# Routed layer kernel: scatters split by pick, numerators and low weight halves on GpSimd, shared addition ahead of the row split

## The edit

The two operations of the numerator leave VectorE for GpSimd, and the addition of the two is cut into halves; the first waits until both has been made, and the second half waits for the first half of gated. The low halves of an expert's weights leave VectorE too. ScalarE scales stage in place in one more pass, and GpSimd subtracts the high half in two operations of 512 columns. GpSimd's order in a step is now: numerators of c, scatters of pick 1 of chunk c-2, row fields and scatters of pick 0 of chunk c-1, low halves of expert c-1. The semaphore of the low halves counts two for each expert, and SyncE's and TensorE's waits on it are doubled. On VectorE the shared addition goes ahead of the row split.

```diff
--- before.py
+++ after.py
@@ -218,6 +218,7 @@
         decay_done = sem("decay_done")
         prep = sem("prep")
         w_high = sem("w_high")
+        w_scaled = sem("w_scaled")
         w_low = sem("w_low")
         ids_made = sem("ids_made")
         pad_made = sem("pad_made")
@@ -322,7 +323,7 @@
                 src = xT[:, bass.ds(c.half, 1), c.par * CH:c.par * CH + CH + 1]
                 sp.dma_start(xt[c.par][:, :], src.rearrange("p a n -> p (a n)")).then_inc(xt_in[c.par], 16)
                 if not first:
-                    sp.wait_ge(w_low, c.n - 1)
+                    sp.wait_ge(w_low, c.n * 2 - 2)
                 sp.dma_start(stage[c.par][:, :],
                              w_rt[bass.ds(c.n, 1), :, :].rearrange("a p n -> (a p) n")).then_inc(stage_in[c.par], 16)
 
@@ -552,7 +553,7 @@
             pe.wait_ge(slote_done, CHUNKS)
             pe.wait_ge(x1t_done, CHUNKS)
             pe.wait_ge(hid_done, CHUNKS * SF)
-            pe.wait_ge(w_low, E)
+            pe.wait_ge(w_low, 2 * E)
             pe.wait_ge(table_ready, 1)
             words = expert_words(0)
             e = {}
@@ -620,6 +621,8 @@
                 act.wait_ge(stage_in[c.par], c.half * 16 + 16)
                 nc.scalar.activation(rt_w[:, bass.ds(c.n, 1), 0, :].rearrange("p a n -> p (a n)"), stage[c.par][:, :],
                                      ACT.Copy, scale=SW).then_inc(w_high, 1)
+                act.wait_ge(w_high, c.n + 1)
+                nc.scalar.activation(stage[c.par][:, :], stage[c.par][:, :], ACT.Copy, scale=SW).then_inc(w_scaled, 1)
 
             def normalise(c):
                 act.wait_ge(norm_done, c.n * 2 + 2)
@@ -786,15 +789,6 @@
                     dve.wait_ge(sums_carried, c.half + 1)
                 v.tensor_tensor_scan(S[:, 2, 1:CH + 1], expd[:, 1, 0, :], expd[:, 0, 0, :], S[:, 2, 0:1], ALU.mult, ALU.add).then_inc(q_done, 1)
 
-            def numerator_a(c):
-                dve.wait_ge(p_done, c.n + 1)
-                v.tensor_tensor(ap_[:, :], expd[:, 0, 1, :], state[c.par][:, 1, 0:CH], ALU.mult).then_inc(ap_done, 1)
-
-            def numerator_b(c):
-                dve.wait_ge(ap_done, c.n + 1)
-                dve.wait_ge(bv_done, c.n + 1)
-                v.tensor_tensor(num[:, :], ap_[:, :], bv[:, :], ALU.add).then_inc(num_done, 1)
-
             def old_part(c):
                 dve.wait_ge(q_done, c.n + 1)
                 v.tensor_tensor(aq[:, :], state[c.par][:, 2, 0:CH], expd[:, 0, 1, :], ALU.mult).then_inc(aq_done, 1)
@@ -816,10 +810,9 @@
                 for i in range(2):
                     half = slice(i * CH // 2, (i + 1) * CH // 2)
                     v.reciprocal(inverse[:, half], both[:, half]).then_inc(inverse_done, 1)
-                    if i == 0:
-                        dve.wait_ge(num_done, c.n + 1)
-                    elif q is not None:
+                    if i == 1 and q is not None:
                         choose_max(q)
+                    dve.wait_ge(num_done, c.n * 2 + i + 1)
                     dve.wait_ge(inverse_done, c.n * 2 + i + 1)
                     v.tensor_tensor(gated[:, half], num[:, half], inverse[:, half], ALU.mult).then_inc(gated_done, 1)
 
@@ -886,13 +879,6 @@
                     dve.wait_ge(high_done, c.n * 2 + i + 1)
                     v.scalar_tensor_tensor(out=rows_h[c.par][:, half, C:2 * C], in0=x, scalar=SX, in1=rows_h[c.par][:, half, 0:C],
                                            op0=ALU.mult, op1=ALU.subtract).then_inc(rows_done, 1)
-
-            def low_weights(c):
-
-                high, low = (rt_w[:, bass.ds(c.n, 1), s, :].rearrange("p a n -> p (a n)") for s in range(2))
-                dve.wait_ge(w_high, c.n + 1)
-                v.scalar_tensor_tensor(out=low, in0=stage[c.par][:, :], scalar=SW, in1=high,
-                                       op0=ALU.mult, op1=ALU.subtract).then_inc(w_low, 1)
 
             def take_logits(c):
                 dve.wait_ge(logit_ready, c.n + 1)
@@ -1006,9 +992,7 @@
                     if q is not None:
                         scan_p(c)
                     denominators(c)
-                    numerator_a(c)
                     join(c)
-                    numerator_b(c)
                     gated_out(c, q)
                 elif q is not None:
                     choose_max(q)
@@ -1036,11 +1020,10 @@
                 if q is not None and isinstance(q.n, int) and q.n == CHUNKS - 1:
                     keep_counts(1, CHUNKS)
                     late_units()
-                if c is not None:
-                    low_weights(c)
-                    split_rows(c)
                 if q is not None:
                     add_shared(q)
+                if c is not None:
+                    split_rows(c)
 
             def low_shared():
 
@@ -1257,6 +1240,28 @@
 
                 g_.tensor_tensor(waiter[:, :], zeros[:, :], zeros[:, :], ALU.add)
 
+            def numerators(c):
+
+                pool.wait_ge(p_done, c.n + 1)
+                pool.wait_ge(bv_done, c.n + 1)
+                pool.wait_ge(both_done, c.n + 1)
+                g_.tensor_tensor(ap_[:, :], expd[:, 0, 1, :], state[c.par][:, 1, 0:CH], ALU.mult).then_inc(ap_done, 1)
+                pool.wait_ge(ap_done, c.n + 1)
+                for i in range(2):
+                    half = slice(i * CH // 2, (i + 1) * CH // 2)
+                    if i == 1:
+                        pool.wait_ge(gated_done, c.n * 2 + 1)
+                    g_.tensor_tensor(num[:, half], ap_[:, half], bv[:, half], ALU.add).then_inc(num_done, 1)
+
+            def low_weights(c):
+
+                high, low = (rt_w[:, bass.ds(c.n, 1), s, :].rearrange("p a n -> p (a n)") for s in range(2))
+                pool.wait_ge(w_high, c.n + 1)
+                pool.wait_ge(w_scaled, c.n + 1)
+                for i in range(2):
+                    half = slice(i * FF, (i + 1) * FF)
+                    g_.tensor_tensor(low[:, half], stage[c.par][:, half], high[:, half], ALU.subtract).then_inc(w_low, 1)
+
             def row_fields(c):
 
                 field = rows[c.par][:, :, C:ROW]
@@ -1265,31 +1270,41 @@
                 g_.tensor_copy(field[:, :, 0], row_ids[:, bass.ds(c.n * TILES, TILES), 0]).then_inc(ids_done, 1)
                 g_.tensor_copy(field[:, :, 1], top_f[:, 0, :]).then_inc(ids_done, 1)
 
-            def scatter(c):
-
-                pool.wait_ge(ids_done, c.n * 2 + 2)
-                pool.wait_ge(mixrow_done, c.n * 2 + 2)
-                pool.wait_ge(slot_done, c.n + 1)
-                hold_wait()
-                for k in range(TOP_K):
-                    for t in range(TILES):
-                        g_.indirect_dma_start(sorted_x, bass.IndirectOffsetOnAxis(ap=slot[c.par][:, k, t:t + 1].bitcast(U32), axis=0),
-                                              rows[c.par][:, t, :], None).then_inc(scattered[c.par], 16)
-
-            def step(q):
-                row_fields(q)
-                scatter(q)
+            def scatter(c, k):
+
+                if k == 0:
+                    pool.wait_ge(ids_done, c.n * 2 + 2)
+                    pool.wait_ge(mixrow_done, c.n * 2 + 2)
+                    pool.wait_ge(slot_done, c.n + 1)
+                    hold_wait()
+                for t in range(TILES):
+                    g_.indirect_dma_start(sorted_x, bass.IndirectOffsetOnAxis(ap=slot[c.par][:, k, t:t + 1].bitcast(U32), axis=0),
+                                          rows[c.par][:, t, :], None).then_inc(scattered[c.par], 16)
+
+            def step(c, q, p):
+                if c is not None:
+                    numerators(c)
+                if p is not None:
+                    scatter(p, 1)
+                if q is not None:
+                    row_fields(q)
+                    scatter(q, 0)
+                    low_weights(q)
 
             pool.wait_ge(consts_in, 48)
             g_.memset(zeros[:, :], 0).then_inc(ids_made, 1)
             pool.wait_ge(ids_made, 1)
             g_.memset(pad[:, :, 0:C], 0.0).then_inc(pad_made, 1)
             g_.memset(pad[:, :, C:ROW], float(TOKENS * TOP_K)).then_inc(pad_made, 1)
-            step(Chunk(0, 0))
-            step(Chunk(0, 1))
-            with pool.Fori(1, CHUNKS // 2) as h:
-                step(Chunk(h, 0))
-                step(Chunk(h, 1))
+            step(Chunk(0, 0), None, None)
+            step(Chunk(0, 1), Chunk(0, 0), None)
+            step(Chunk(1, 0), Chunk(0, 1), Chunk(0, 0))
+            step(Chunk(1, 1), Chunk(1, 0), Chunk(0, 1))
+            with pool.Fori(2, CHUNKS // 2) as h:
+                step(Chunk(h, 0), Chunk(h - 1, 1), Chunk(h - 1, 0))
+                step(Chunk(h, 1), Chunk(h, 0), Chunk(h - 1, 1))
+            step(None, Chunk(CHUNKS // 2 - 1, 1), Chunk(CHUNKS // 2 - 1, 0))
+            scatter(Chunk(CHUNKS // 2 - 1, 1), 1)
 
             def put_results(n):
```

## The computation

```python
# layer 1: RWKV attention
xk = x*time_mix_k + xx*(1-time_mix_k)        # xx: x moved by one token; xv, xr alike
k, v, r = xk @ W_key, xv @ W_value, xr @ W_receptance
def step(carry, kv_t):                       # over the 1024 tokens of a sequence
    p, q, o = carry
    no = maximum(o, u + kt); A = exp(o - no); Bc = exp(u + kt - no)
    y = (A*p + Bc*vt) / (A*q + Bc)
    no2 = maximum(w + o, kt); A2 = exp(w + o - no2); B2 = exp(kt - no2)
    return (A2*p + B2*vt, A2*q + B2, no2), y
x = layernorm(x + (sigmoid(r) * wkv) @ W_output)
# layer 2: 2 shared experts and 2 of 8 routed experts, hidden width 512
raw = x @ centroids.T
top_idx = top_k(sigmoid(raw + routing_bias), 2)
top_w = softmax(gathered sigmoid(raw))
shared = gelu(x @ Wfc_sh) @ Wproj_sh         # summed over the 2 shared experts
routed = sum over the 2 picks of top_w * gelu(x @ Wfc_r[e]) @ Wproj_r[e]
out = layernorm(x + shared + routed)
```

## The kernel as it stood

| what | value |
|---|---|
| median of 3 runs | 381.07 us |
| profiled execution | 382.74 us |
| its span in the trace | 380.9 us |
| TensorE matmul busy | 312.8 us (82%) |
| VectorE busy | 311.5 us (82%) |
| ScalarE busy | 217.0 us (57%) |
| GpSimd busy | 163.3 us (43%) |
| chain that ended last | DVE 48%, PE 37%, issue 6%, ACT 4%, DMA 3% |
| xt loads issued, middle of the first stage | at 77.04, 101.10, 124.85, 148.60 us |

### Profiler output for the unedited kernel

One profiled execution on the slowest core, in us unless ns is written; L12 is line 12 of the kernel. 1 busy time (PEld: TensorE's weight loads), 2 busy tenths in 40 slices (PEclk: granted clock), 3 DMA queues, 4 the chain that ended last, 5 costly groups with the idle time before them and its releaser, 6 DMA issues.

```text
span 380.9 us, 9109 instructions
## 1 busy us (share of the span) xinstructions
PE 312.8 (82%) x2792; PEld 239.2 (63%) x2792; DVE 311.5 (82%) x979; ACT 217.0 (57%) x404; POOL 163.3 (43%) x173
## 2 busy tenths in 40 slices
PE   3656989899898998988784979999999999962940
PEld 1242674675646757466572769999899999961410
DVE  2899899999999999998898069888788888850796
ACT  1606548566485674857736237767676777740071
POOL 0000007237073370724607158777677677771000
PEclk9975899999999999999997799999999999995885
DMA  7302002031120310200101547433423331106724
GB/s 236 109 0 84 2 28 93 22 91 51 30 91 21 85 55 28 91 21 17 44 1 54 119 106 146 106 75 107 108 72 96 79 73 51 46 21 189 251 85 138
DMA packets 29545, 29.72 MB, mean 78 GB/s; under 512 B 4396, under 2 KB 25133, under 8 KB 29376
## 3 DMA queue, kind: packets, MB, share of 16 engines
q1 hardware_dynamic: 24960, 20.66, 20.2%
q0 software_dynamic: 4544, 8.54, 6.8%
HBM read 17.34 MB, written 12.75 MB: 79 GB/s over the span
## 4 chain that ended last, share of the span: by engine, by line
DVE 48%; PE 37%; issue 6%; ACT 4%; DMA 3%; DVEq 0%; POOLq 0%; SPq 0%; POOL 0%; ACTq 0%
PE ps L544 14%; PE ps L528 13%; DVE inverse L818 7%; DVE state L787 3%; DVE state L778 3%; PE ps L439 2%; DVE state L759 2%; PE ps L513 2%; PE ps L581 2%; DVE bst L874 2%; ACT x L627 2%; DVE both L810 1%; DVE aq L800 1%; DVE bst L1227 1%; DVE gated L824 1%
## 5 line engine op out<-in xcount | busy, mean ns | idle before, releaser
L1299 POOL DMA_INDIRECT routed_y<-ys,unit_id x78 | 82.1, 1052 | 29.4 <-issue 24.9
L1276 POOL DMA_INDIRECT sorted_x<-rows,slot x64 | 70.3, 1099 | 18.6 <-issue 18.6
L439 PEld LDWEIGHTS ps<-sh_raw,hid 128*128 128x128 f32 x512 | 67.0, 196 | 17.8 <-issue 7.2
L439 PE MATMUL ps<-sh_raw,hid 128*128 128x128 f32 x512 | 69.2, 282 | 5.7 <-ACT hid L648 5.7
L648 ACT ACTIVATE hid<-ps 128x512 f32<-128x512 f32 x64 | 37.4, 596 | 40.3 <-PE ps L430 40.2
L528 PE MATMUL ps<-ux,rt_w 128*128 128x256 f16 x468 | 57.5, 273 | 0.8 <-ACT ux L701 0.8
L544 PE MATMUL ps<-rt_w,hid_h 128*128 x624 | 57.0, 219 | 0.3 <-DVE hid_l L1194 0.2
L1194 DVE SCALAR_TENSOR_TENSOR hid_l<-hid,hid_h 128x512 f16<-128x512 f32 x78 | 54.3, 697 | 2.7
L544 PE MATMUL ps<-rt_w,hid_l 128*128 x312 | 54.4, 219 | 0.0
L430 PE MATMUL ps<-x1t,sh_w 128*128 128x512 f16 x192 | 52.5, 390 | 0.0
L544 PEld LDWEIGHTS ps<-rt_w,hid_h 128*128 128x128 f16 x624 | 49.6, 98 | 1.9 <-issue 0.6
(11 more groups left out here) (155 smaller groups left out, 495.5 us busy)
## 6 DMA issues: line engine op xcount, KB each, us to landing
xs<-sorted_x SPq DMA_DIRECT2D x39, 132.0 KB, 2.3
stage<-in_w_rt SPq DMA_DIRECT2D x8, 512.0 KB, 3.4
rt_w<-routed_y SPq DMA_DIRECT2D x8, 512.0 KB, 7.3
xt<-in_xT SPq DMA_DIRECT2D x8, 256.5 KB, 3.1
out<-base SPq DMA_DIRECT2D x8, 256.0 KB, 2.5
routed_y<-ys,unit_id POOLq DMA_INDIRECT x78, 2.4
sorted_x<-pad SPq DMA_DIRECT2D x9, 132.0 KB
sh_raw<-in_w_sh SPq DMA_DIRECT2D x1, 1024.0 KB, 6.3
```

Source lines behind the costliest of these rows:

```text
L439: mm = nc.tensor.matmul(Y[:, t * C:(t + 1) * C], HID[f % 4][:, t * P:(t + 1) * P], sh_raw[:, 1, f * P:(f + 1) * P], start=(f == 0 and t == ...
L1276: g_.indirect_dma_start(sorted_x, bass.IndirectOffsetOnAxis(ap=slot[c.par][:, k, t:t + 1].bitcast(U32), axis=0), rows[c.par][:, t, :], Non ...
L1299: g_.indirect_dma_start(routed_y, bass.IndirectOffsetOnAxis(ap=unit_id[:, n % MR, k:k + 1].bitcast(U32), axis=0), ys[n % YR][:, k, :], Non ...
```

## On the chip

Run time went up by 19.2%.

The kernel after takes 454.58 us (median of 4 runs, 454.24 to 455.46) against 380.98 us (median of 4 runs of the kernel before): 73.6 us slower, ratio 1.192, 95% interval 1.188 to 1.196. The forecast was slower, 436 us with a range of 418 to 450 us. The direction came as forecast; the time lies 4.6 us above the range.

What follows compares the result with a forecast made beforehand. VectorE sets a first-stage step of 23.7 us, but after the change SyncE's queue order makes five steps wait for xt. Sum: 381 + 55 - 4 + 5 = 437 us; predicted 436 us, range 418 to 450 us.

Steps and rivals of the forecast that it cites:

- The main cause: First stage, SyncE's queue: late low halves hold stage and the next xt load; 11 us a step in five steps, 55 us.
- The chain from the scatters to the keys: Steps c = 1 to 5: waiter at 129.35, scatters end 135.4, subtractions 137.9, xt lands about 142, wanted at 129.79.
- the keys' matmuls at full clock: First stage, after xt lands at about 142: keys come at 144 instead of 131.6; a lower clock was named only as possible.
- The numerators: First stage, VectorE: moving them away takes 0.9 us off the 11.9 us delay in each waiting step.
- The gain in the steps that do not wait: First stage, the other three steps, which load no xt: 1.4 us gained in each, 4 us in all.
- The entry to the second stage: Last low halves come behind four scatters and hold the second stage's first matmul by about 5 us.
- a forecast of 56 us: Whole kernel, the loss summed on top of 381 us: 55 us, less 4 us, plus 5 us.
- The rival: SyncE reaches the xt loads in time, only VectorE's saving counts: about 370 us; faster by over 0.5% had chance 0.04.

## Afterwards

### Why the prediction was right in its mechanism and wrong in its size

**The main cause, as forecast.** SyncE issues its loads in one fixed order, and the wait for the low halves of expert c, ahead of the stage load (raw weights) of chunk c+2, also holds every load behind it. The change makes these low halves one step later and behind four scatters, so the next xt load, TensorE's input for the keys, lands some 12 us after TensorE has run out of work, in five steps. The number that shows it: with only the xt loads put ahead of the stage loads, and all the moved work left where the change put it, the kernel took 394.65 us instead of 454.58 us. With the low halves alone back on VectorE it took 379.37 us, and with GpSimd making them one step earlier, right behind the numerators, 383.59 us, against 381.26 us for the kernel before.

**The chain from the scatters to the keys: right in its sum, in part by luck.** From GpSimd's waiter, the small operation ahead of the scatters, to TensorE's first matmul on the new xt I took 12.65 us (129.35 to 142). The five steps have 12.2 to 12.7 us (one of them 12.69, from 165.21 to 177.90). The pieces were off and cancelled. The two subtractions, estimated at 2 to 3.5 us, took 2.27 us; xt landed 3.7 us after its issue rather than 3.1 us, with the stage load issued just ahead of it. And I had read 1.03 us as what GpSimd needs for the waiter's two columns. After the change it takes 0.19 us. Before, VectorE's low halves ran beside it in seven of eight cases, and it ended with them; in the eighth, where nothing of the kind ran, it took 0.19 us too:

```profile
129.12 1.22 DVE L894 SCALAR_TENSOR_TENSOR rt_w<-stage,rt_w 128x1024 f32 x1
129.35 1.03 POOL L1258 TENSOR_TENSOR waiter<-zeros 128x2 int32<-128x2 int32 x1 [4.52 <-DVE rows L951]
...
221.30 0.19 POOL L1258 TENSOR_TENSOR waiter<-zeros 128x2 int32<-128x2 int32 x1 [10.31 <-DVE rows L951]
```

**The step that failed: the keys' matmuls at full clock.** I gave 2 us from the first of these matmuls to VectorE's scan (142 to 144). It took 3.81 us in one step (141.12 to 144.93) and 3.6 to 3.8 us over the five. I had written that resumed matmuls may run at a lower clock, and gave it no term in the sum. After 12 us of idleness the pair took 2.07 us where it had taken 1.02 us at the full clock, and the granted clock from 141.1 to 144.9 us was 0.50: the lower level, 1.2 GHz. That is 1.6 to 1.8 us in each of the five steps, some 9 us; moved up by these, the range of 418 to 450 us would have held the measured time. The Trainium skill (page TensorE: Matmul & The Clock Gate, section "What's actually happening") has two levels, 1.2 and 2.4 GHz, the lower one after idleness; the trace agrees, with the granted clock at 0.50 while the resumed matmuls ran and 1.00 for the same matmuls before.

**The numerators: oversized by a third.** I gave 0.9 us a step. From the start of the denominator's sum (den) to the end of the first half of the division's result (gated) it took 4.59 us before (116.43 to 121.02) and 3.99 us after (152.75 to 156.74), a gain of 0.6 us, as GpSimd's first operation takes 1.09 us where VectorE's took 0.68 us, and VectorE now waits 0.31 us for the numerator (num). The Trainium skill (GPSIMD Engine Reference, section 3.1) puts an addition on GpSimd at about twice VectorE's time for 2048 columns; here, for a multiplication of 512 columns, it was 1.6 times.

**The gain in the steps that do not wait: hardly any.** I forecast 1.4 us in each of three such steps, 4 us. A step with the wait costs 12.8 us more (36.66 against 23.85 us), five of them 64 us, and the first stage lost 62.6 us: so the rest brought 1.4 us. The last of these steps even took 23.98 us from one chunk's normalisation statistics to the next's, where 22.97 us were taken before:

```profile
241.39 1.76 PE L395 MATMUL ps<-xt,att_w 128*128 128x512 f32 x2
242.95 1.91 PE L396 MATMUL ps<-xt,att_w 128*128 128x512 f32 x2
243.84 2.27 POOL L1263 TENSOR_TENSOR rt_w<-stage,rt_w 128x512 f32 x2
245.40 0.74 DVE L788 COPY state<-state 128x2 f32<-128x2 f32 x1
```

The two pairs of matmuls took 1.08 and 1.02 us before, at a granted clock of 1.00, and ran at 0.54 here; the logits behind them come late, and a copy of two columns, 0.16 us before, took 0.74 us and ended with GpSimd's low halves. ScalarE waited 1.32 us for its late stage load, but behind this copy VectorE waited for nothing but 0.31 us for num.

**The entry to the second stage: undersized.** I gave 5 us for the last low halves behind four scatters. From the last chunk's statistics to TensorE's first matmul of the second stage it is 8.6 us more; 6.6 us are TensorE's idle time just ahead of it (7.87 against 1.23 us). With the low halves ahead of those scatters it fell to 1.25 us. The other 2 us were not taken apart.

In sum, against a forecast of 56 us: 9 us more in the five steps (12.8 instead of 11 us each; the lower clock gives 8.8, the numerators 1.5, and the chain, on average 0.2 us shorter than forecast, takes 1.2 back), 2.6 us less gain elsewhere and 4.3 us more from the second stage's entry on give the 71.9 us of the spans. The rival, that the xt loads go out in time and about 370 us result, fell with both its parts: they did not, and where an experiment made them do so, the time was 379 to 395 us and not 370.

### What to carry to other kernels

When a piece of work moves to another engine, find every wait on its semaphore and ask what stands behind that wait in the same queue: here a load that had nothing to do with the moved work paid 60 us. A wait in a fixed queue holds for all that follows it, so put loads in the order in which they are needed and keep the one with the latest condition last. Price a stall with TensorE's return at half clock in it, and look at what the other engine's operations do to those that run beside them.

### What the runs showed of the hardware

GpSimd's two-input operations hold up VectorE's. With the low halves beside gated, an operation with two inputs in SBUF took 1.24 us instead of 0.43 us; with them beside the normalisation, one on four columns took 2.87 instead of 0.17 us; each ended within 0.3 us of GpSimd's pair of operations. A copy of two columns that met the low halves in the kernel after took 0.74 instead of 0.16 us. MAX8, with one input, kept its 0.31 us for four beside them. The reciprocals beside the numerators kept 1.75 us. It works the other way too: GpSimd's two-column waiter took 1.03 instead of 0.19 us beside VectorE's 1.22 us of low halves. The Trainium skill (SBUF — State Buffer, section "SBUF: two separate sides") calls the pair of ports that the two engines share an exclusive lock, taken for a whole instruction by a VectorE operation with two SBUF inputs or by GpSimd's, whichever starts first. The stretched rows of gated and of the waiter agree; the four-column row does not agree with the order, as its record began 0.55 us ahead of GpSimd's, and the runs do not show why.

What this costs shows in two kernels that differ in where the low halves are made. On GpSimd beside gated the kernel took 383.59 us; on VectorE, which then has 1.22 us more to do in each step, and without ScalarE's added pass, 379.37 us. By the traces 0.8 us a step of the difference is the stretched gated, while the 1.22 us saved were lost again in a wait for TensorE.
